# Butterfly and two-point stages at the end of a transformer kernel: weights and first tokens prepared inside the linear loop, tokens transposed ahead of output products, groups ordered by pair

## The diff under test

- The transposes of W2 and the column form of the hidden bias move from the start of the first butterfly stage to the end of the projections and to tile 1 of the linear loop; the Gelu table is loaded before the loop. The first group's normalising, transposing and copying move to tiles 7, 8 and 10 of the loop.
- The first hidden products no longer wait for all of X, but for the PSUM banks that they write.
- Tokens of group q+2 are transposed ahead of the output products of group q, and copied behind the Gelus of group q+1. The weights of the two-point stage are made in two parts, with output products between them.
- Both butterfly stages and the norm of the two-point stage take the groups in the order 0, 2, 1, 3. The two-point stage starts with two groups normalised; the norm of the last one is applied behind its first step.
- GpSimd adds the two-point bias in two halves of two 128 x 512 pieces each, where it was one 128 x 2048 operation.
- The first group of the second butterfly stage is normalised and transposed, and the Gelu table loaded, inside the last two-point step. The result is stored in four parts as groups end, where it was one store.

The diff, cut to its core:

```diff
-BF_ORDER = [[0, 1, 2, 3], [0, 2, 1, 3]]
+BF_ORDER = [0, 2, 1, 3]
...
+            tiles = out.rearrange("b (i p) d -> b p i d", p=P)
+            for q, g in enumerate(BF_ORDER):
+                sp.wait_ge(x_ready[8], GROUP * (q + 1))
+                b, i = divmod(GROUP * g, NI)
+                sp.dma_start(tiles[b, :, i:i + GROUP, :], X[:, GROUP * g:GROUP * g + GROUP, :]).then_inc(stored, 16)
+            sp.wait_ge(stored, 16 * NG)
...
+                pe.wait_ge(bf_bias, 1)
+                pe.wait_ge(xt_ready[4], NG)
+                for c in range(BFC):
+                    last = nc.tensor.transpose(bank(7)[:, P * c:P * c + P], BF_C[:, P * c:P * c + P], ident)
+                last.then_inc(bf_w2_psum, 1)
...
+                    if T == 1:
+
+                        pe.wait_ge(bf_w2_ready, 1)
+                        for c in range(BFC):
+                            last = mm(bank(7)[:, c:c + 1], B1R[0:1, 1, P * c:P * c + P], ones[0:1, 0:1],
+                                      start=True, stop=True)
+                        last.then_inc(bf_w2_psum, 1)
+                    if T == NI:
+                        pe.wait_ge(bf_w2_ready, 2)
+                        ln_transposes(5, BF_ORDER[0], 7, XN, 0)
...
-            def two_point_weights():
+            def two_point_products():
 
                 pe.wait_ge(s_load, 48 + 64)
+                pe.wait_ge(x_ready[5], NT)
                 nc.tensor.transpose(bank(4)[:, 0:P], SW[:, 0, :], ident)
                 nc.tensor.transpose(bank(4)[:, P:2 * P], SW[:, 2, :], ident).then_inc(sw_psum, 1)
                 mm(bank(6, P), SW[:, 0, :], SW[:, 1, :], start=True, stop=True).then_inc(sw_psum, 1)
+
+            def two_point_columns():
                 pe.wait_ge(sw_ready, 2)
                 pe.wait_ge(sw_mask, 1)
                 mm(bank(4)[:, 3 * P:4 * P], SWT[:, 0, :], SCB, start=True, stop=True).then_inc(sw_psum, 1)
 
-            def two_point_tokens(g):
+            def two_point_tokens(q):
 
                 pe.wait_ge(xt_ready[5], NG)
-                if g > 0:
-                    pe.wait_ge(xt_ready[6], g)
-                ln_transposes(6, g, 7, XN)
+                if q > 0:
+                    pe.wait_ge(xt_ready[6], q)
+                ln_transposes(6, BF_ORDER[q], 7, XN, q)
+
+            def butterfly_tokens(f, q):
+                k_ln = 5 + 2 * f
+                if q > 0:
+                    pe.wait_ge(xt_ready[k_ln], q)
+                elif f == 1:
+                    pe.wait_ge(xt_ready[6], NG)
+                ln_transposes(k_ln, BF_ORDER[q], 7, XN, q)
 
             def butterfly_ffn(f):
-                if stop < 6 + 2 * f:
-                    return
                 k_ln = 5 + 2 * f
-
-                pe.wait_ge(x_ready[k_ln], NT)
-                if f == 0:
-
-                    pe.wait_ge(bf_bias, 1)
-                    for c in range(BFC):
-                        last = nc.tensor.transpose(bank(4)[:, P * c:P * c + P], BF_C[:, P * c:P * c + P], ident)
-                    for c in range(BFC):
-                        last = mm(bank(5)[:, c:c + 1], B1R[0:1, 1, P * c:P * c + P], ones[0:1, 0:1],
-                                  start=True, stop=True)
-                    last.then_inc(bf_w2_psum, 1)
-                def tokens(q):
-                    if q > 0:
-                        pe.wait_ge(xt_ready[k_ln], q)
-                    ln_transposes(k_ln, BF_ORDER[f][q], 7, XN, q)
 
                 def hidden(q):
                     n = f * NG + q
-                    g = BF_ORDER[f][q]
+                    g = BF_ORDER[q]
                     pe.wait_ge(xt_ready[k_ln], q + 1)
+                    if n == 0:
+                        pe.wait_ge(ls_masked, NT)
+                    if n == NG:
+                        pe.wait_ge(so_ready, NS)
                     for c in range(BFC):
+                        if n == 0 and c == 2:
+                            pe.wait_ge(x_ready[5], NT - 1)
 
                         if n >= 1:
                             pe.wait_ge(bf_h_ready, BFC * (n - 1) + c + 1)
...
                     n = f * NG + q
                     if n == 0:
                         pe.wait_ge(bf_w2_ready, 2)
+                    if n == 1:
+                        pe.wait_ge(sw_mask, 1)
+                    if n == NG + 1:
+                        pe.wait_ge(x_ready[7], NT)
                     if q >= 2:
                         pe.wait_ge(x_ready[k_ln + 1], GROUP * (q - 1))
                     pe.wait_ge(bf_h_ready, BFC * (n + 1))
...
                                       W2[:, c, :], start=(c == 0), stop=(c == BFC - 1))
                     last.then_inc(bf_y_psum, 1)
 
-                tokens(0)
                 hidden(0)
+                butterfly_tokens(f, 1)
                 for q in range(NG):
                     if q + 1 < NG:
-                        tokens(q + 1)
                         hidden(q + 1)
-                    if f == 0 and stop > 6:
-                        if q == 0:
-                            pe.wait_ge(bf_w2_ready, 2)
-                            two_point_weights()
-                        if q == NG - 1:
-                            for g in range(2):
-                                two_point_tokens(g)
+                    if q + 2 < NG:
+                        butterfly_tokens(f, q + 2)
+                    if f == 0:
+                        (two_point_products, two_point_columns, lambda: two_point_tokens(0),
+                         lambda: two_point_tokens(1))[q]()
                     outputs(q)
 
             def two_point_attention():
...
-                two_point_tokens(2)
                 pe.wait_ge(sw_ready, 3)
                 project(0)
-                two_point_tokens(3)
+                two_point_tokens(2)
+                project(1)
                 for n in range(NS):
-                    if n + 1 < NS:
+                    if n == 1:
+                        two_point_tokens(3)
+                    if 1 <= n < NS - 1:
                         project(n + 1)
                     pe.wait_ge(so_ready, n + 1)
+                    if n == 0:
+                        pe.wait_ge(x_ready[6], NT)
                     if n >= 2:
                         pe.wait_ge(so_left, n - 1)
                     for k in range(4):
                         last = nc.tensor.transpose(bank(4 + n % 2)[:, P * k:P * k + P], SO[:, n % 2, k // 2, k % 2, :], ident)
                     last.then_inc(so_psum, 1)
+                    if n == NS - 1:
+                        butterfly_tokens(1, 0)
                     pe.wait_ge(so_left, n + 1)
...
+                act.wait_ge(bf_w2_psum, 1)
+                nc.scalar.copy(W2.rearrange("p c n -> p (c n)"), bank(7)).then_inc(bf_w2_ready, 1)
+                load_table(ACT.Gelu)
                 for T in range(NT):
+                    if T == 2:
+                        act.wait_ge(bf_w2_psum, 2)
+                        nc.scalar.copy(B1[:], bank(7, BFC)).then_inc(bf_w2_ready, 1)
+                    if T == NI - 1:
+                        layer_norm_finish(5, BF_ORDER[0])
+                    if T == NI + 2:
+                        evac_xt(5, BF_ORDER[0], 7, 0)
                     b, c = divmod(T, NI)
                     if c < NI - 1:
                         n = T - b
...
 
             linear_attention()
 
-            def two_point_weights():
+            def two_point_products():
                 act.wait_ge(s_load, 48 + 64)
                 act.wait_ge(sw_psum, 1)
                 nc.scalar.copy(SWT.rearrange("p c m -> p (c m)"), bank(4, 2 * P)).then_inc(sw_ready, 1)
                 nc.scalar.copy(SQZ[:, 0:P], SW[:, 0, :]).then_inc(sw_ready, 1)
+
+            def two_point_columns():
                 act.wait_ge(sw_psum, 3)
                 nc.scalar.copy(SQZ[:, P:2 * P], bank(4)[:, 3 * P:4 * P]).then_inc(sw_ready, 1)
 
             def butterfly_ffn(f):
-                if stop < 6 + 2 * f:
-                    return
                 k_ln = 5 + 2 * f
-                load_table(ACT.Gelu)
                 if f == 0:
-                    act.wait_ge(bf_w2_psum, 1)
-                    nc.scalar.copy(W2.rearrange("p c n -> p (c n)"), bank(4)).then_inc(bf_w2_ready, 1)
-                    nc.scalar.copy(B1[:], bank(5, BFC)).then_inc(bf_w2_ready, 1)
+                    layer_norm_finish(5, BF_ORDER[1])
+                    layer_norm_finish(5, BF_ORDER[2])
                     act.wait_ge(bf_w2_ready, 2)
-                by_act = (NG - 1, NG // NB)[f]
-                for q in range(2):
-                    layer_norm_finish(k_ln, BF_ORDER[f][q])
-                evac_xt(k_ln, BF_ORDER[f][0], 7, 0)
+                else:
+                    layer_norm_finish(7, BF_ORDER[1])
                 for q in range(NG):
                     n = f * NG + q
-                    if q + 2 < by_act:
-                        layer_norm_finish(k_ln, BF_ORDER[f][q + 2])
-                    if q + 1 < NG:
```

(101 more changed lines are left out.)

2 lines of the change are left out of this document (removed).

## What the kernel has to compute

```python
def _layernorm(x): ...                      # normalise over the last axis, no gain or bias

x = x + linear_attention(_layernorm(x))     # _L1_attn_a_ref
x = x + butterfly_ffn(_layernorm(x))        # _L1_ffn_ref
x = x + two_point_attention(_layernorm(x))  # _L1_attn_b_ref
x = x + butterfly_ffn(_layernorm(x))        # _L1_ffn_ref, the same weights again

def butterfly_ffn(x):                       # x is 2 x 1024 x 128, hidden width 512
    h = butterfly(x @ W_exp + b_exp, up_weights)       # 9 stages of 2x2 mixes: linear in h
    h = gelu(h + up_bias)
    return butterfly(h, down_weights) @ W_con + b_con + down_bias

def two_point_attention(x):                 # batch axis of x is attended over: 2 tokens
    q = einsum('tbm,mhd->tbhd', x, q_weight)
    w = softmax(-squared_distance(q[t], q[s]) / sqrt(head_dim), over the 2 tokens s)
    XA = einsum('tbm,hmn->tbhn', x, q_weight q_weight^T / sqrt(head_dim))
    return (w applied to XA, times v_weight) @ out_w.T + out_b
```

## The kernel as it stood

| what | value |
|---|---|
| median of 3 executions | 1252.75 us |
| the profiled execution, its own time | 1256.23 us |
| the profiled execution, its span | 1254.3 us |
| busy in the span: TensorE / VectorE / ScalarE / GpSimd | 1033.0 / 954.2 / 649.7 / 511.4 us |

### Its profile

How to read it: one execution, slowest core, us unless ns; L and a number is a source line. 1 busy time by engine, 2 the same in 40 slices (tenths; PEclk the granted TensorE clock), 3 DMA queues, 4 the chain that set the end, 5 groups by cost and what they waited for, 6 DMA issues and landing times. The chain is left out here.

```text
span 1254.3 us, 19876 instructions
## 1 busy us (share of the span) xinstructions
PE 1033.0 (82%) x6123; PEld 602.0 (48%) x6123; DVE 954.2 (76%) x2438; ACT 649.7 (52%) x1083; POOL 511.4 (41%) x745
## 2 busy tenths in 40 slices
PE   6868989997888994765699999999998656877767
PEld 4456777745667773553222222232222335664545
DVE  5449997738999764978799999999999399671650
ACT  3535455423544542232368898878888513523332
POOL 1226544205654421556444654533557146103330
PEclk9979999998999998886579999999999879888879
DMA  6654222334422201000000001000111000000001
GB/s 172 165 172 129 74 68 67 80 122 135 134 68 68 68 0 64 1 0 1 1 1 18 18 1 35 18 34 18 45 56 36 24 1 1 1 1 1 1 1 34
DMA packets 53367, 60.53 MB, mean 48 GB/s; under 512 B 2042, under 2 KB 48034, under 8 KB 53284
## 3 DMA queue, kind: packets, MB, share of 16 engines
q1 hardware_dynamic: 53284, 59.51, 15.6%
HBM read 40.56 MB, written 18.94 MB: 47 GB/s over the span
## 5 line engine op out<-in xcount | busy, mean ns | idle before, releaser
L1917 DVE TENSOR_REDUCE BIG<-PS 128x1 f32<-128x512 f32 x512 | 319.3, 683 | 28.1 <-PE PS L987 26.6
L1423 ACT ACTIVATE MID<-PS 128x1024 f32<-128x1024 f32 x193 | 192.0, 1025 | 37.3 <-PE PS L997 35.6
L2144 POOL TENSOR_TENSOR MID<-MID 128x256 f32<-128x256 f32 (+1 forms) x128 | 101.5, 796 | 243.0 <-ACT MID L1308 219.3
L987 PE MATMUL PS<-MID 64*128 64x512 bf16 x512 | 165.4, 404 | 7.7 <-DVE BIG L1917 3.3
L771 PE MATMUL PS<-BIG,XNT 128*128 (+4 forms) x384 | 152.9, 510 | 2.5 <-DVE BIG L1781 1.4
L800 PEld LDWEIGHTS PS<-BIG,MID 128*128 128x128 f32 x1152 | 142.9, 197 | 14.6 <-issue 8.1
L800 PE MATMUL PS<-BIG,MID 128*128 (+1 forms) x1152 | 145.8, 282 | 0.2 <-ACT MID L1322 0.2
L1305 ACT ACTIVATE MID<-BIG,GT 128x128 f32 (+13 forms) x112 | 81.1, 724 | 122.8 <-DVE MID L1712 122.2
L997 PE MATMUL PS<-MID 64*128 64x512 bf16 x512 | 126.1, 388 | 2.8 <-ACT MID L1423 2.1
L790 PE MATMUL PS<-CST,MID 128*128 128x128 f32 x576 | 90.1, 285 | 44.9 <-DVE MID L1744 43.8
L1322 ACT COPY MID<-PS 128x512 f32<-128x512 f32 (+3 forms) x192 | 84.5, 474 | 71.7 <-PE PS L790 71.2
(11 more groups left out here) (303 smaller groups left out, 1898.1 us busy)
## 6 DMA issues: line engine op xcount, KB each, us to landing
skew<-MID SPq DMA_DIRECT2D x16, 1024.0 KB, 4.7
MID<-skew SPq DMA_DIRECT2D x16, 1024.0 KB, 5.4
BIG<-sums SPq DMA_DIRECT2D x2, 3584.0 KB, 27.4
MT<-in_L_ffn_up_weights SPq DMA_DIRECT2D x5, 512.0 KB, 3.8
NW<-in_L_ffn_down_weights SPq DMA_DIRECT2D x5, 512.0 KB, 3.6
NW<-in_L_ffn_up_weights SPq DMA_DIRECT2D x4, 512.0 KB, 3.7
MT<-in_L_ffn_down_weights SPq DMA_DIRECT2D x4, 512.0 KB, 3.6
skew<-CST SPq DMA_DIRECT2D x2, 512.0 KB, 4.5
```

The costliest lines, as they stand in the source:

```text
L987: mm(d_bank(D_AT[e]), Q1T[u % 2][rows, h // 2, P * i:P * i + P], KT[u % 2][rows, h // 2, BANK * c:BANK * c + BANK], start=True, stop=True) ...
L1423: nc.scalar.activation(PSLOT[n % NP], slot, ACT.Exp).then_inc(a_left, 1)
L1917: nc.vector.reduce_max(MX[:, u % 2, i, h, c:c + 1], d_bank(n), AX.X).then_inc(d_left, 1)
L2144: ptt(E[:, k, c:c + w], E[:, k, c:c + w], WN[:, T % 2, bass.ds(h, 1), 256 - w:256].rearrange("p o s -> p (o s)"), ALU.mult).then_inc(ew_re ...
```

## Expected

From the loop's end, TensorE and its waits for feeding engines bound the path. Minus 17.5, 9, 5 and 2.5 us, against plus 1 to 2, gave about minus 32: 1220.5 us, range 1213 to 1231.

## On the chip

Change in run time: -2.7%.

With the change the kernel took 1219.76 us, median of four executions (1217.89 to 1220.47); before, 1253.12 us in the same comparison (1252.25 to 1254.04). The ratio is 0.9731, 95% interval 0.9715 to 0.9748. The profiled execution of the changed kernel took 1219.19 us, its span is 1217.4 us.

The account below looks back on a forecast made before the run.

Parts of the forecast that it names:

- What bounds these stages: Loop's end to the store: the path runs through TensorE and its waits for feeding engines, not any one busy engine.
- The other side of the prediction: Loop work and ScalarE's and GpSimd's queues delay carried state and norms, TensorE stays slow: about 1258 us; slower, chance 0.03.
- First stage: Loop's end to two-point projections: earlier first group, three 1.36 us waits gone, projections near 1157 instead of 1174.47: minus 17.5 us.
- Work in the loop: Linear loop: copy of W2, Gelu table load and small products delay its start and first tiles: plus 1 to 2 us.
- Two-point stage: First projections to second butterfly stage, 36.4 us: shorter VectorE operation, table load and normalising behind other work: minus 9 us.
- the 4.53 us operation: VectorE's operation in the two-point stage beside GpSimd's wide bias; with that split and earlier, about 4 us go.
- the table load and the normalising at the stage's end: Between two-point and second butterfly stages: both move behind other work, within the stage's minus 9 us.
- Second stage and store: Second butterfly stage: three 1.36 us waits and about 1 us at its start go, minus 5; quarter-size last store, minus 2.5.

## Review

### Why the prediction was right, and where it was not

The forecast was 1220.5 us, the time 1219.76. The direction and the mechanism came out. That the size came out within 1 us is luck: its terms miss in both directions by up to 5 us.

**What bounds these stages: right, and the main cause.** The prediction said that the path runs through TensorE and its waits for the engines that feed it. From the loop's end to the last output product TensorE's idle time fell from 31.7 to 13.1 us, and its busy time from 93.2 to 80.4 us. Of the busy time, about 5 us are work that moved ahead of the loop's end, and 5.1 are products that no longer run slow. Undoing the parts one at a time gave that time back: 12.7 us of the trace with weights and first group prepared behind the loop, 7.2 with tokens transposed behind the output products, 4.8 with the second stage's first group prepared behind the two-point stage, 2.9 with one store. That is 27.6 of the 34.3 us that the two traces differ by behind the loop's last tile, if the parts add up, which no run tested. The rest, in GpSimd's order, the order of the groups and the two-point stage's, was not undone alone. Nor were the parts of each step: the 12.7 us hold the early weights, the early first group and the dropped wait for all of X together.

**The other side of the prediction: not so.** It warned that the added work and the in-order queues could hold up the loop while TensorE stays slow, about 1258 us, a figure for which it gave no sum. The loop was not held up, and TensorE did not stay slow. The clock is a part of the gain, not the main cause. The eight hidden products that open each butterfly stage went from 6.14 and 6.44 us to 3.60 and 3.85, 5.1 us of the 34.3. They ran slow behind the pauses that the preparation left (granted clock 0.68 from 1125 to 1145 us before, TensorE busy for 11.81 of 20 us): with that preparation put back they took 6.32 us, and 5.61 in the second stage, 2.7 and 1.8 us of the 27.6 above. The short waits of 1.36 us did not lower it: with those back, the products kept 3.67 us.

**First stage: forecast 17.5 us, measured 21.3.** The term was sized too small. The first hidden products were put at 1123 to 1124 us, right behind the loop's last tile, and the second set at about 1129, 12 us earlier than it was. The first set needs only its tokens and free banks and began 1.9 us ahead of the last tile's statistics, at the full clock (3.60 us), and the second set stood 2.97 us behind those statistics, not about 6: 14.9 us earlier. From there to the projections 6.5 us went. The prediction had added three waits of 1.36 us there, one of which, the second group's, was already in its 12 us; two waits, shorter gaps around the transposes and the 1.4 us of a third group's transposes that went behind the first projections make the 6.5.

**Work in the loop: forecast 1 to 2 us of cost, measured none.** From first score to last statistics the loop takes 29.6 us with it and 29.9 without, though at a granted clock of 1.00 against 0.89, so a small cost may be covered. In the loop VectorE is busy for 25.4 of 29.6 us and ScalarE for 11.2, so ScalarE and TensorE had the room.

**Two-point stage: forecast 9 us, measured 3.9. This step failed.** The forecast took about 4 us off the 4.53 us operation, and its 9 leave 5 for the table load and the normalising at the stage's end. By the starts of the stage's four steps on VectorE:

| part of the stage, us | before | after |
|---|---|---|
| first projections to step 0 | 3.73 | 5.17 |
| step 0 to step 1 | 7.69 | 4.58 |
| step 1 to step 2 | 7.75 | 8.74 |
| step 2 to step 3 | 6.68 | 6.68 |
| step 3 to the second butterfly stage | 10.55 | 7.36 |

The first two lines gave 1.7 us and not 4. The operation did fall to 0.42 us, but the forecast took GpSimd's bias for done with once it was split. Its cost moved: 1.9 us to the third group's norm (3.01 us for 1.12) and 0.85 us to step 1 (1.27 us for 0.42). Moving the first half of the bias ahead of that norm brought the 1.9 us back; that kernel took 1216.12 us. The last line gave 3.2 us and not 5. The third line lost 1.0: the fourth group's transposes and copy came between step 0 and the third projections, which the forecast had not priced. With them put ahead of the output products, the kernel took 1215.56 us and its stage 3.3 us less than the changed kernel's. Of that, 1.1 us is the order alone, taken against an execution of the old order whose third projections also took 1.99 us.

The other 2.2 us go with TensorE's half clock: the third projections took 3.78 us in the changed kernel's trace and in three more of this order, and 1.99 in a fifth. The slow projections are no new loss, as the second and third projections took 3.56 and 3.30 us before, and what sets the clock there stays open.

**Second stage and store: forecast 5 and 2.5 us, measured 6.3 and 2.8.** Three waits of 1.35 us, less one of 0.82 that is left, and the opening products (6.44 us, now 3.85) make 5.8 of the first; the prediction had put about 1 us on this start, which gave 2.6. For the store, 256 KB landed 2.3 us after issue (median of the four) where 1 MB took 5.1.

So 3.8 us too little for the first stage, 1.3 for the second and 1 to 2 for the loop were offset, by luck, by 5 us too much for the two-point stage; in all the trace gave 34.3 us behind the loop where about 32 were forecast.

### What to carry to other kernels

When the busiest engine of a stretch waits 1 to 4 us at each start of a group, look for its feeders' in-order queues: let the next group's transposes and copies stand ahead of the long products, and prepare the first group inside the loop before, where the other engines have room. Where one engine's operation holds up another's, as GpSimd's bias did VectorE's, splitting it moved 2.7 of 4.1 us elsewhere; look where the pieces will stand, and put them where the other engine waits anyway. And undo parts one at a time: a total that comes out right can hide one term of 9 us that gave 3.9.

### What the runs showed of the hardware

- GpSimd's 128 x 512 additions (1.25 us each, two in a row) stretched four VectorE normalising operations from 1.12 to 3.01 us, and with the additions moved away these took 1.12 again. One 128 x 2048 addition of 4.52 us stretched one of 0.42 us to 4.53.
- The granted TensorE clock differed between executions with the same instructions: 0.56 and 0.85 over some 11 us of the two-point stage, worth 2.2 us, and 0.77 and 1.00 over the first 22 us ahead of the linear loop, where the stretch took 26.2 and 22.5 us. In the first case TensorE had been busy for 4.3 of the 8.8 us ahead in both. The Trainium skill, page "TensorE: Matmul & The Clock Gate", section "What's actually happening", names two levels of it, 1.2 and 2.4 GHz. The projections agree, 3.78 us and 1.89 us for the same eight.
- A store of 256 KB landed 2.3 us after issue, one of 1 MB 5.1 us; storing in four parts took 2.9 us off the end of the kernel.
- The unchanged code ahead of these stages ended up to 4.7 us apart over eight executions, so a trace's span is compared from a fixed point on.
